# Output products of a two-attention block in fp32 from whole operands instead of three split products

### Which function is being tuned?

```python
def _attention(xq, xkv, wq, wk, wv, wo, bo):      # 16 heads of 64
    q, k, v = xq @ wq, xkv @ wk, xkv @ wv          # reshaped to (B, S, 16, 64)
    attn = softmax(einsum('bihd,bjhd->bhij', q, k) * 64 ** -0.5)
    out = einsum('bhij,bjhd->bihd', attn, v).reshape(B, S, 1024)
    return out @ wo + bo                           # wo: 1024 x 256
h = _layernorm(x, ln1_g, ln1_b)                    # x: 2 x 1024 x 256, fp32
x = _attention(h, h, sa_wq, sa_wk, sa_wv, sa_wo, sa_bo) + x
h = _layernorm(x, ln2_g, ln2_b)
x = _attention(h, cond_emb, ca_wq, ca_wk, ca_wv, ca_wo, ca_bo) + x   # 154 rows of cond_emb
h = _layernorm(x, ln3_g, ln3_b)
p = h @ ff_w1 + ff_b1                              # 256 -> 2 x 1024
a, gate = p[..., :1024], p[..., 1024:]
return a * gelu(gate) @ ff_w2 + ff_b2 + x
```

### What was edited?

All output products take the normalised output `o` and the weight as loaded, one fp32 product for each of the two tiles of rows, without `o_high`, `o_low` and the weights' `split`; these steps leave `ORDER`. The first pair's weights (`split`, "qk", 0) get their high part from VectorE instead of ScalarE. The first gate product (f = 0) is an fp32 product too, from `w1` as loaded and `h_full`, and the split of that weight part leaves out its 128 columns. Each table load of ScalarE writes a column of its own. `WHOLE_PAIRS` is empty, so `K` and `Q` multiply as before.

```diff
+WHOLE_PAIRS = ()
+WHOLE_OUTPUTS = tuple(range(2 * PAIRS))
...
-    do(("split", "o", 5), ("Y", 3), ("load", "o", 8), ("Q", 6), ("Q_low", 6), ("K", 6, 1), ("K_again", 6, 1), ("load", "qk", 10), ("split", "ca_wv", 0))
+    do(("move", 5), ("K_low", 6, 0), ("K_again", 6, 0), ("P", 4, 0), ("P", 4, 1), ("P", 4, 2), ("P", 4, 3), ("split", "qk", 7), ("Y", 3))
...
-    do(("D", 15), ("recip", 15), ("cross_P", 7, 0), ("cross_P", 7, 1), ("Y", 13), ("o_high", 14), ("o_low", 14), ("table", "Sqrt"), ("normalise", 15))
-    do(("o_high", 15), ("o_low", 15), ("Y", 14), ("Y", 15), ("split", "ff", 5), ("residual", 1), ("warm", 12, PV_BANK), ("root", 3), ("table", "Gelu"))
+    do(("recip", 15), ("cross_P", 7, 0), ("cross_P", 7, 1), ("Y", 13), ("table", "Sqrt"), ("normalise", 15), ("Y", 14), ("Y", 15), ("split", "ff", 5))
...
-            cols = slice((n - 2) * BANK, (n - 1) * BANK)
+            cols = slice((n - 2) * BANK + P * (n - 2 == KF * P // BANK), (n - 1) * BANK)
...
             def Y(item):
                 G = item[1]
-                if G == LOW_BY_POOL:
+                if G in WHOLE_OUTPUTS:
+                    pe.wait_ge(s_on, G + 1)
+                    pe.wait_ge(s_o[G % NO], 16 * (G // NO + 1))
+                elif G == LOW_BY_POOL:
...
                 for t in range(OT):
                     rows = slice(t * P, (t + 1) * P)
-                    mm = products(psum[:, Y_BANK, t * DM:(t + 1) * DM],
-                                  three(o_hi[G % 2][:, rows], o_lo[G % 2][:, rows], wo_hi[:, G % NO, :], wo_lo[:, G % NO, :]),
-                                  first=G % PAIRS == 0 and t == 0, last=G % PAIRS == PAIRS - 1)
+                    pairs = three(o_hi[G % 2][:, rows], o_lo[G % 2][:, rows], wo_hi[:, G % NO, :], wo_lo[:, G % NO, :])
+                    if G in WHOLE_OUTPUTS:
+                        pairs = [(o_n[G % 2][:, rows], o_raw[:, G % NO, :])]
+                    mm = products(psum[:, Y_BANK, t * DM:(t + 1) * DM], pairs, first=G % PAIRS == 0 and t == 0, last=G % PAIRS == PAIRS - 1)
...
             def up(f, gate):
...
+                whole = gate and f == 0
+                if whole:
+                    pe.wait_ge(s_w1, 16)
+                else:
                     pe.wait_ge(s_ff_lo, 6)
...
+                    if whole:
+                        pe.wait_ge(s_hf, h_parts(("turn_own", 1), k))
+                        pairs = [(w1_raw[:, k, cols], h_full[:, 1, k * OWN:(k + 1) * OWN])]
...
             def split(what, G=0):
-                if what == "qk" and 0 < G < PAIRS:
+                if what == "qk" and G < PAIRS:
                     dve.wait_ge(s_qk[G % NQK], 16 * (G // NQK + 1))
...
             def normalise(G):
...
-                after(dve, s_o_lo, G - 1)
+                if G - 2 in WHOLE_OUTPUTS:
+                    dve.wait_ge(s_y, G - 1)
```

More of the change, by code:

```diff
@@ L11 @@
+import itertools
 from contextlib import ExitStack
@@ L65 @@
 LAST_ADDED = 3
+WHOLE_PAIRS = ()
+WHOLE_OUTPUTS = tuple(range(2 * PAIRS))
+WHOLE_GATE = 0
 def by_vector(G, i):
@@ L90, in schedule @@
     do(("X", 1, 3), ("S", 0, 5), ("S", 0, 6), ("X", 1, 4), ("S", 0, 7), ("V", 1, 0), ("X", 1, 5), ("K", 2, 0), ("X", 1, 6), ("X", 1, 7), ("columns", 1))
-    do(("split", "o", 0), ("move", 1), ("K_low", 2, 0), ("K_again", 2, 0), ("Q_low", 2), ("P", 0, 0), ("P", 0, 1), ("P", 0, 2), ("P", 0, 3))
-    do(("split", "ctx"), ("split", "qk", 3), ("split", "o", 1), ("Q", 2), ("K", 2, 1), ("K_low", 2, 1), ("K_again", 2, 1), ("load", "qk", 6))
-    do(("V", 1, 1), ("V", 1, 2), ("P", 0, 4), ("P", 0, 5), ("P", 0, 6), ("P", 0, 7), ("D", 0))
+    do(("move", 1), ("K_low", 2, 0), ("K_again", 2, 0), ("Q_low", 2), ("P", 0, 0), ("P", 0, 1), ("P", 0, 2), ("P", 0, 3), ("split", "ctx"))
@@ L95, in schedule @@
+    do(("split", "qk", 3), ("Q", 2), ("K", 2, 1), ("K_low", 2, 1), ("K_again", 2, 1), ("load", "qk", 6), ("V", 1, 1), ("V", 1, 2), ("P", 0, 4))
+    do(("P", 0, 5), ("P", 0, 6), ("P", 0, 7), ("D", 0))
     do(("S", 1, 0), ("X", 2, 0), ("S", 1, 1), ("X", 2, 1), ("X", 2, 2), ("S", 1, 2), ("recip", 0), ("S", 1, 3), ("S", 1, 4), ("normalise", 0))
-    do(("o_high", 0), ("X", 2, 3), ("S", 1, 5), ("S", 1, 6), ("o_low", 0), ("X", 2, 4), ("S", 1, 7), ("V", 1, 3), ("X", 2, 5), ("K", 3, 0))
-    do(("X", 2, 6), ("X", 2, 7), ("columns", 2), ("move", 2), ("K_low", 3, 0), ("K_again", 3, 0), ("P", 1, 0), ("P", 1, 1), ("P", 1, 2), ("P", 1, 3))
@@ L98, in schedule @@
-    do(("split", "qk", 4), ("split", "o", 2), ("load", "o", 5), ("Q", 3), ("Q_low", 3), ("K", 3, 1), ("K_low", 3, 1), ("K_again", 3, 1), ("load", "qk", 7))
-    do(("V", 1, 4), ("V", 1, 5), ("P", 1, 4), ("P", 1, 5), ("P", 1, 6), ("P", 1, 7), ("D", 1))
+    do(("X", 2, 3), ("S", 1, 5), ("S", 1, 6), ("X", 2, 4), ("S", 1, 7), ("V", 1, 3), ("X", 2, 5), ("K", 3, 0), ("X", 2, 6), ("X", 2, 7), ("columns", 2))
+    do(("move", 2), ("K_low", 3, 0), ("K_again", 3, 0), ("P", 1, 0), ("P", 1, 1), ("P", 1, 2), ("P", 1, 3), ("split", "qk", 4), ("load", "o", 5))
@@ L101, in schedule @@
+    do(("Q", 3), ("Q_low", 3), ("K", 3, 1), ("K_low", 3, 1), ("K_again", 3, 1), ("load", "qk", 7), ("V", 1, 4), ("V", 1, 5), ("P", 1, 4))
+    do(("P", 1, 5), ("P", 1, 6), ("P", 1, 7), ("D", 1))
     do(("S", 2, 0), ("X", 3, 0), ("S", 2, 1), ("X", 3, 1), ("S", 2, 2), ("recip", 1), ("Y", 0), ("S", 2, 3), ("X", 3, 2), ("S", 2, 4), ("normalise", 1))
-    do(("o_high", 1), ("X", 3, 3), ("S", 2, 5), ("S", 2, 6), ("o_low", 1), ("X", 3, 4), ("S", 2, 7), ("V", 1, 6), ("X", 3, 5), ("K", 4, 0))
-    do(("X", 3, 6), ("X", 3, 7), ("columns", 3), ("move", 3), ("K_low", 4, 0), ("K_again", 4, 0), ("P", 2, 0), ("P", 2, 1), ("P", 2, 2), ("P", 2, 3))
@@ L104, in schedule @@
[L104 to L108, removed]
@@ L109, in schedule @@
-    do(("columns", 4), ("move", 4), ("K_low", 5, 0), ("K_again", 5, 0), ("P", 3, 0), ("P", 3, 1), ("P", 3, 2), ("P", 3, 3), ("split", "qk", 6))
-    do(("split", "o", 4), ("Y", 2), ("load", "o", 7), ("Q", 5), ("Q_low", 5), ("K", 5, 1), ("K_low", 5, 1), ("K_again", 5, 1), ("load", "qk", 9))
-    do(("load", "ca_wv"), ("load", "ca_wk"), ("P", 3, 4), ("P", 3, 5), ("P", 3, 6), ("P", 3, 7), ("D", 3))
+    do(("X", 3, 3), ("S", 2, 5), ("S", 2, 6), ("X", 3, 4), ("S", 2, 7), ("V", 1, 6), ("X", 3, 5), ("K", 4, 0), ("X", 3, 6), ("X", 3, 7), ("columns", 3))
@@ new lines, in schedule @@
+    do(("move", 3), ("K_low", 4, 0), ("K_again", 4, 0), ("P", 2, 0), ("P", 2, 1), ("P", 2, 2), ("P", 2, 3), ("split", "qk", 5), ("Y", 1))
+    do(("load", "o", 6), ("Q", 4), ("Q_low", 4), ("K", 4, 1), ("K_low", 4, 1), ("K_again", 4, 1), ("load", "qk", 8), ("V", 1, 7), ("P", 2, 4))
+    do(("P", 2, 5), ("P", 2, 6), ("recip", 2), ("P", 2, 7), ("D", 2))
+    do(("S", 3, 0), ("X", 4, 0), ("S", 3, 1), ("X", 4, 1), ("S", 3, 2), ("S", 3, 3), ("X", 4, 2), ("S", 3, 4), ("normalise", 2), ("X", 4, 3))
+    do(("S", 3, 5), ("S", 3, 6), ("X", 4, 4), ("K", 5, 0), ("S", 3, 7), ("X", 4, 5), ("X", 4, 6), ("X", 4, 7), ("columns", 4), ("move", 4))
@@ L113, in schedule @@
+    do(("K_low", 5, 0), ("K_again", 5, 0), ("P", 3, 0), ("P", 3, 1), ("P", 3, 2), ("P", 3, 3), ("split", "qk", 6), ("Y", 2), ("load", "o", 7))
+    do(("Q", 5), ("Q_low", 5), ("K", 5, 1), ("K_low", 5, 1), ("K_again", 5, 1), ("load", "qk", 9), ("load", "ca_wv"), ("load", "ca_wk"), ("P", 3, 4))
+    do(("P", 3, 5), ("P", 3, 6), ("P", 3, 7), ("D", 3))
     do(("S", 4, 0), ("X", 5, 0), ("S", 4, 1), ("X", 5, 1), ("S", 4, 2), ("recip", 3), ("S", 4, 3), ("S", 4, 4), ("X", 5, 2), ("normalise", 3))
-    do(("o_high", 3), ("X", 5, 3), ("S", 4, 5), ("S", 4, 6), ("o_low", 3), ("X", 5, 4), ("K", 6, 0), ("S", 4, 7), ("X", 5, 5), ("X", 5, 6))
@@ L115, in schedule @@
-    do(("X", 5, 7), ("columns", 5), ("move", 5), ("K_low", 6, 0), ("K_again", 6, 0), ("P", 4, 0), ("P", 4, 1), ("P", 4, 2), ("P", 4, 3), ("split", "qk", 7))
-    do(("split", "o", 5), ("Y", 3), ("load", "o", 8), ("Q", 6), ("Q_low", 6), ("K", 6, 1), ("K_again", 6, 1), ("load", "qk", 10), ("split", "ca_wv", 0))
-    do(("P", 4, 4), ("K_low", 6, 1), ("P", 4, 5), ("P", 4, 6), ("P", 4, 7), ("D", 4))
+    do(("X", 5, 3), ("S", 4, 5), ("S", 4, 6), ("X", 5, 4), ("K", 6, 0), ("S", 4, 7), ("X", 5, 5), ("X", 5, 6), ("X", 5, 7), ("columns", 5))
@@ L119, in schedule @@
+    do(("move", 5), ("K_low", 6, 0), ("K_again", 6, 0), ("P", 4, 0), ("P", 4, 1), ("P", 4, 2), ("P", 4, 3), ("split", "qk", 7), ("Y", 3))
+    do(("load", "o", 8), ("Q", 6), ("Q_low", 6), ("K", 6, 1), ("K_again", 6, 1), ("load", "qk", 10), ("split", "ca_wv", 0), ("P", 4, 4), ("K_low", 6, 1))
+    do(("P", 4, 5), ("P", 4, 6), ("P", 4, 7), ("D", 4))
     do(("S", 5, 0), ("X", 6, 0), ("S", 5, 1), ("X", 6, 1), ("S", 5, 2), ("recip", 4), ("S", 5, 3), ("S", 5, 4), ("X", 6, 2), ("normalise", 4))
-    do(("o_high", 4), ("X", 6, 3), ("S", 5, 5), ("S", 5, 6), ("o_low", 4), ("S", 5, 7), ("X", 6, 4), ("K", 7, 0), ("X", 6, 5), ("X", 6, 6))
@@ L121, in schedule @@
-    do(("X", 6, 7), ("columns", 6), ("move", 6), ("K_low", 7, 0), ("K_again", 7, 0), ("P", 5, 0), ("P", 5, 1), ("P", 5, 2), ("P", 5, 3), ("add", 5, 6))
```

(102 more changed lines are left out.)

31 lines of the change are left out of this document (18 added, 13 removed).

### What did one profiled run look like?

The page is one execution under the profiler, slowest core; times in us unless marked ns, Lnnn a source line. Parts: engine busy times, 40 slices in busy tenths (PEclk is TensorE's granted clock), DMA queues, the critical chain, the costliest instruction groups (busy, mean ns, idle before and its releaser), DMA issues.

```text
span 236.9 us, 4441 instructions; the slowest of 8 cores (235.6 to 236.9 us)
## 1 busy us (share of the span) xinstructions
PE 223.9 (95%) x1512; PEld 179.0 (76%) x1512; DVE 176.3 (74%) x314; ACT 144.8 (61%) x294; POOL 136.6 (58%) x116
## 2 busy tenths in 40 slices
PE   7599999999999999999999999997889999988994
PEld 7487789769769778777697777694677786677994
DVE  3979875668847759789999996259677998875543
ACT  3456677355566557466466546868978877556441
POOL 8142829945935935959996777693317558542000
PEclk9979999999999999999999999999999999999999
DMA  5994260050022242079320580068120022000001
GB/s 152 274 233 156 53 133 0 3 133 1 3 44 70 45 93 40 7 148 240 78 69 8 114 191 23 3 147 252 45 48 2 3 41 28 3 0 3 0 0 47
DMA packets 14405, 17.36 MB, mean 73 GB/s; under 512 B 6032, under 2 KB 9840, under 8 KB 13936
## 3 DMA queue, kind: packets, MB, share of 16 engines
q1 hardware_dynamic: 14240, 17.07, 30.3%
q10 hardware_dynamic: 144, 0.01, 0.0%
HBM read 12.58 MB, written 0.26 MB: 54 GB/s over the span
## 4 chain that ended last, share of the span: by engine, by line
PE 78%; DVE 12%; ACT 5%; issue 2%; DMA 1%; POOL 1%; DVEq 0%; ACTq 0%; POOLq 0%
PE psum L522 54%; PE psum L628 13%; PE psum L595 6%; PE psum L742 3%; DVE recip L937 2%; DVE h_full L861 2%; DMA probs<-in_x 1%; DVE keys L896 1%; PE psum L771 1%; ACT queries L1071 1%; PE psum L711 1%; DVE cross_keys L968 1%; DVE max_parts L912 1%; DVE o_lo L948 1%; ACT queries_late L1071 1%
## 5 line engine op out<-in xcount | busy, mean ns | idle before, releaser
L1099 ACT ACTIVATE probs<-psum 128x512 f32<-128x512 f32 (+1 forms) x80 | 44.0, 595 | 19.6 <-PE psum L522 17.6
L1232 POOL TENSOR_TENSOR prob_sums<-prob_sums,probs 128x512 f32<-128x512 f32 x39 | 50.4, 1293 | 5.6
L912 DVE TENSOR_REDUCE max_parts<-psum 128x1 f32<-128x512 f32 x64 | 41.5, 679 | 15.0 <-PE psum L595 14.7
L522 PEld LDWEIGHTS psum<-queries,keys 128*128 128x128 f32 x256 | 35.3, 189 | 5.3 <-issue 3.4
L522 PE MATMUL psum<-queries,keys 128*128 128x256 f32 x256 | 38.0, 285 | 0.1
L937 DVE RECIPROCAL recip<-psum 128x256 f32<-128x256 f32 x16 | 28.1, 1755 | 5.3 <-PE psum L522 5.0
L628 PE MATMUL psum<-probs,values 128*64 128x256 f32 x256 | 31.1, 385 | 0.0
L522 PE MATMUL psum<-h_both,pair_wqk_hi 128*128 128x512 f32 (+1 forms) x96 | 27.7, 377 | 2.6 <-POOL pair_wqk_lo L1203 2.5
L1203 POOL TENSOR_TENSOR pair_wqk_lo<-pair_wqk,pair_wqk_hi 128x512 fp32r<-128x512 f32 (+1 forms) x16 | 16.2, 1013 | 22.1 <-DVE pair_wqk_hi L874 11.1
L1071 ACT ACTIVATE queries<-psum 64x256 fp32r<-64x256 f32 x48 | 18.1, 378 | 14.3 <-PE psum L522 13.9
L1232 POOL TENSOR_TENSOR prob_sums<-probs 128x512 f32<-128x512 f32 (+1 forms) x12 | 15.5, 1289 | 19.3 <-ACT probs L1099 19.3
(11 more groups left out here) (116 smaller groups left out, 454.9 us busy)
## 6 DMA issues: line engine op xcount, KB each, us to landing
keys<-keys SPq DMA_DIRECT2D x32, 128.0 KB, 2.4
pair_wqk<-in_qk_self SPq DMA_DIRECT2D x8, 256.0 KB, 4.7
w<-in_ff_w SPq DMA_DIRECT2D x1, 2048.0 KB, 9.9
probs<-in_x SPq DMA_DIRECT2D x4, 256.0 KB, 4.6
wv<-in_sa_wv SPq DMA_DIRECT2D x2, 512.0 KB, 8.2
pair_wo<-in_sa_wo SPq DMA_DIRECT2D x8, 128.0 KB, 8.5
pair_wqk<-in_q_cross SPq DMA_DIRECT2D x8, 128.0 KB, 2.5
pair_wo<-in_ca_wo SPq DMA_DIRECT2D x8, 128.0 KB, 2.9
```

The costliest lines, as they stand in the source:

```text
L522: mm = pe.matmul(out_ap, w, x, start=first and i == 0, stop=last and i == len(pairs) - 1, skip_group_check=True)
L912: dve.tensor_reduce(m_part[:, h, t, half:half + 1], psum[:, bank_of(item), :], AX.X, ALU.max).then_inc(s_x_read, 1)
L1099: act.activation(prob(U)[0:n, :], psum[0:n, bank, :], ACT.Exp, scale=SCALE).then_inc(s_exp, 1)
L1232: pool.tensor_tensor(total, first, prob(U)[0:n], ALU.add).then_inc(s_acc, 1)
```

### How long did it take before?

| what | value |
|---|---|
| median of 3 runs | 238.71 us |
| the profiled execution: its own time | 238.89 us |
| its span from first to last instruction, slowest core | 236.9 us (cores 235.6 to 236.9) |
| TensorE busy | 223.9 us (95%) |
| VectorE busy | 176.3 us (74%) |
| ScalarE busy | 144.8 us (61%) |
| GpSimd busy | 136.6 us (58%) |
| shares of the chain that ended last | PE 78%, DVE 12%, ACT 5%, issue 2%, DMA 1%, POOL 1% |

### What happened to the run time?

New time over old: 0.9953, so close to no change.

The changed kernel takes 238.07 us (median of 18 runs, 237.00 to 238.59) where the kernel before takes 239.05 us (18 runs, 238.31 to 240.01). The ratio is 0.9953, 95% interval 0.9940 to 0.9966: 1.0 us faster, and clear of zero. The profiled execution spans 235.7 us on its slowest core.

The account below looks back on a forecast made before the run. TensorE was taken to set self-attention's pace, with the other savings from the chain of waits. Terms +1.9 - 0.7 - 0.4 + 0 - 0.7 - 0.6 = -0.5 us took 238.7 to 238.2; freed queues made it 238.0, range 236.2 to 240.2.

Parts of the forecast that it names:

- a guess for freed queues: In cross-attention, freed VectorE and ScalarE queues may bring a little more, taking the forecast from 238.2 to 238.0 us.
- Each output product takes 0.20 us more of TensorE: Per pair, four fp32 records take 0.90 us instead of 0.70 for six split ones; eight self pairs cost 1.6 us.
- The extra 0.3: In self-attention, changes between kinds of product on TensorE cost perhaps 0.3 us more.
- Self-attention hides none of it: TensorE, busy 128.74 of 129.00 us in self-attention, hides none of the products' added time: +1.9 us in the sum.
- The first weights' split on VectorE saves 0.7 us: At the start, the split leaves ScalarE, 0.53 us on the path; VectorE can do it before ScalarE is free: 0.7 saved.
- Turn to cross-attention 0.4: ScalarE's split of an output weight leaves its queue before the cross queries: 0.4 us saved.
- cross-attention nothing: Seven other cross pairs add 1.4 us of TensorE, about equal to the 0.92 us and smaller VectorE waits that go.
- its end 0.7: At cross-attention's end, output remainders of 0.42 and 0.44 us leave the path; the last product gives back 0.2: net 0.7.
- The waits of VectorE that the prediction counted at 0.92 us: In cross-attention, the remainder of the outputs stands on the path once with 0.92 us, which goes.
- The gate product saves 0.6 us: The first gate product, from whole operands, can run while h's 0.44 us remainder is being made: 0.6 us saved.
- The slower side: Full-width fp32 records longer than scaled, or start's gain lost waiting for x's second half: about 241 us; slower side's chance 0.22.

### Why was the prediction right, and where its steps were not?

The forecast was 238.0 us and most likely no move beyond 0.5%; measured were 238.07 us and 1.0 us (0.47%) faster. That the time agrees to 0.07 us is in part luck. The forecast started from 238.71 us, the median of three runs, where 18 runs gave 239.05; the forecast move was 0.7 us, 0.2 of it a guess for freed queues, and the measured one 1.0. And two terms were wrong in opposite directions.

The main cause of the measured gain is not in TensorE's output products as such. It has two parts. First, the gate product of the feed-forward part no longer waits for the split of h: 0.65 us, shown by a kernel with the output products as before, which took 238.35 us beside 239.0 and was shorter only in the last stage (21.88 for 22.52 us). Second, the splits of outputs and output weights that leave ScalarE's, VectorE's and GpSimd's queues: with all of them still made and read by nothing, TensorE's work that of the change, the kernel took 239.33 us where the whole change takes 238.07, and the gain was gone. Most of this relief lies between the residuals after self-attention and after cross-attention: that stage took 51.97 us before, 51.61 with the unread splits and 50.93 without them. The first 0.36 us are the products that no longer wait for the splits of their own operands, less what they cost TensorE; the other 0.68 are the freed queues. What the splits give back is nearly used up by TensorE, and about 0.3 us of it is left.

- **Each output product takes 0.20 us more of TensorE, 1.6 for the eight self pairs, and changes between kinds of product 0.3 more; self-attention hides none of it.** Right in kind, too large. One exchange measures 0.15 us (4.57 us for 4.42), 1.2 for eight. The extra 0.3 did not show. From the first score product to the first residual the kernel took 0.68 us longer (127.79 us for 127.11, medians of the cores). With the cross pairs' products whole in both kernels, adding the self pairs' made the way from first score to second residual 0.64 and 0.52 us longer. A part of the 1.2 came back through the relief: with the unread splits still made, self-attention up to its residual took 128.12 us, without them 127.79. "Self-attention hides none of it" was the step that failed: TensorE busy 128.74 of 129.00 us looks as if it had nothing to give back, but busy time hides short waits: one group of three maxima products stood 0.96 us before, while its weight loads waited for VectorE, and 0.70 after.
- **The first weights' split on VectorE saves 0.7 us.** Failed. The first key product did start 0.57 us sooner, but x landed to first score took 27.07 us for 27.00. GpSimd's remainder of the weights, now made sooner, falls on VectorE's subtractions of h: these took 2.36 us for 1.41 (or GpSimd's 2.17 for 1.27), and the second half of x was ready 1.2 us later. With the split alone put back, the kernel took 237.68 us beside 239.28 for the kernel before, and lost nothing. The Trainium skill, page "GPSIMD Engine Reference", section "Key points", says that GpSimd shares its SBUF interfaces with VectorE and contends with VectorE instructions that have two SBUF inputs. This case's trace agrees: 2.36 us for 1.41 on VectorE, or 2.17 for 1.27 on GpSimd. I had moved one step of the chain and not asked what the sooner start would collide with.
- **Turn to cross-attention 0.4, cross-attention nothing, its end 0.7: 1.1 us in all.** About right. With the cross pairs' products alone the kernel took 238.07 us beside 239.0, and the stage was 0.87 us shorter, TensorE's cost paid. The waits of VectorE that the prediction counted at 0.92 us are gone from the chain. At the end, from the last pair's sum products to the work behind the output products, the chain took 5.07 us before and 4.53 after, so 0.54 for 0.7: TensorE now has the last three output products to do in one piece of 2.81 us.
- **The gate product saves 0.6 us.** Right, 0.65.
- **The slower side: a full-width fp32 record longer than scaled, or the start's gain lost in waiting for the second half of x; then about 241 us.** The first did not come: four records are 0.86 us by the exchange (six fp32r records at 0.118 and 0.15 more), 0.215 each, where 0.225 was scaled from records of 96 rows and 154 columns. The second did come: it is how the start's 0.7 us was lost. The price was not worked out right either: sixteen pairs at 0.35 us are 5.6, and with the 1.3 us of the end of cross-attention and the gate product kept that is 4.3 more, about 243 us, above the predicted range, which ended at 240.2.

Summed by the measured stages: 0.07 at the start, -0.32 between first score and second residual, -0.65 after. That is -0.9 us, and the times say -1.0.

### What carries over to other kernels?

Where one engine is full and the others are not, dropping their work pays only at the few places where the full engine waits for them; look these up in the chain, and do the exchange there alone: eight of the sixteen products brought the larger gain of the stage. A moved step has to be followed to the engine that it wakes and to what that engine then runs beside. When a total comes out right, still compare it stage by stage: here a 0.7 us gain that never came and a 1.9 us cost that was 0.7 hid each other.

### What did the runs show of the hardware that was not expected?

GpSimd's and VectorE's subtractions of two SBUF operands hardly run side by side here. Apart they take 1.41 us (VectorE's pair) and 1.27 (GpSimd's one). Started 0.24 us apart, either VectorE's pair takes 2.36 us or GpSimd's takes 2.17, and which one loses differs from core to core of one execution. The output product of one pair, two tiles of rows by 256 columns, costs TensorE 0.86 us as two fp32 products of two records each and 0.71 as six fp32r products: at this size an fp32 product (0.43 us) is cheaper than four fp32r ones (0.47) and dearer than three (0.35).
